# A graph LSTM on one core: moving the square roots of the normalization inside the table phase

## The edit

VectorE gets four buffers of normalized tiles instead of two and normalizes tile t + 4 at slot t. ScalarE takes a chunk's square root two tiles earlier (four for the first chunk in the loop, whose statistics now go three tiles to a slot instead of two). VectorE uses the root at slots that lie three and four after operation 0, where it was two and three. The indices of the second step are loaded right behind the inputs instead of behind the last table store.

```diff
@@ -16,6 +16,7 @@
 
 FORGET, INPUT, OUTPUT, CAND = range(4)
 ROOT_OPS = 6
+NORMED = 4
 FIRST_TILES = 4
 
 
@@ -109,6 +110,11 @@
                 (x_col if src == "x" else first_col)[t] = n_cols + t - t0
             chunk_cols.append(slice(n_cols if chunk_cols else 0, n_cols + t1 - t0))
             n_cols += t1 - t0
+
+        def rate(c):
+
+            return 3 if c == 2 else 2
+
         chunk_of = {(src, t): c for c, (src, t0, t1, _) in enumerate(STAT_CHUNKS) for t in range(t0, t1)}
         FIRST_CHUNK = 12
 
@@ -129,7 +135,7 @@
         moments = sb("moments", [P, n_cols, 2])
         var_eps, root, inv_root, newton, scale, shift = (
             sb(name, [P, n_cols]) for name in ("var_eps", "root", "inv_root", "newton", "scale", "shift"))
-        normed = sb("normed", [P, 2, dim])
+        normed = sb("normed", [P, NORMED, dim])
         feat = sb("feat", [P, 2, P])
 
         step_idx = sb("step_idx", [P, 2, n_tiles], I32)
@@ -250,6 +256,7 @@
                                  ).then_inc(idx_loaded[0], 16)
                     sp.dma_start(x_sb[0:tail, full_tiles, :], x[full_tiles * P:n_nodes, :]
                                  ).then_inc(x_loaded[len(x_chunks)], 16)
+            sp.dma_start(step_idx[:, 1, :], steps[1:2, :, :].rearrange("a p n -> p (a n)")).then_inc(idx_loaded[1], 16)
             sp.dma_start(w_hh_sb[:, :], w_hh_t).then_inc(weights_loaded, 16)
             sp.dma_start(w_lin_sb[:, :], w_lin_t).then_inc(weights_loaded, 16)
 
@@ -264,7 +271,7 @@
 
             def load_steps(i):
                 for s in range(2):
-                    if isinstance(i, int) and i == 0 and s == 0:
+                    if isinstance(i, int) and i == 0:
                         continue
 
                     wait_from_one(sp, rows_used, sched.full(i, sched.width * s) - sched.full_width)
@@ -348,7 +355,7 @@
             def transpose_tile(t, b, n):
                 pe.wait_ge(tile_normed, t + 1)
                 wait_from_one(pe, feat_ready, t - 1)
-                nc.tensor.transpose(ps[:, 2 + b, 0:n], normed[0:n, b, :], ident[0:n, 0:n]
+                nc.tensor.transpose(ps[:, 2 + b % 2, 0:n], normed[0:n, b, :], ident[0:n, 0:n]
                                     ).then_inc(tile_transposed, 1)
 
             def table_tile(t, k, n):
@@ -360,7 +367,7 @@
             def four_tiles(c):
                 last = isinstance(c, int) and c == full_tiles // 4 - 1
                 for k in range(4):
-                    transpose_tile(4 * c + k + 1, (k + 1) % 2, tail if last and k == 3 else P)
+                    transpose_tile(4 * c + k + 1, (k + 1) % NORMED, tail if last and k == 3 else P)
                     table_tile(4 * c + k, k, P)
 
             pe.wait_ge(ident_set, 2)
@@ -543,7 +550,8 @@
 
             take_roots(0)
             relu_tile(0, P)
-            roots_at = {0: 1} | {start + 8: c for c, (*_, start) in enumerate(STAT_CHUNKS) if start is not None}
+            roots_at = {0: 1} | {start + (t1 - t0) // rate(c): c
+                                 for c, (_, t0, t1, start) in enumerate(STAT_CHUNKS) if start is not None}
             for t in range(n_tiles):
                 if t + 1 < n_tiles:
                     relu_tile(t + 1, P if t + 1 < full_tiles else tail)
@@ -677,8 +685,8 @@
             def norm_tile(t):
                 n, col = (tail if t == full_tiles else P), x_col[t]
                 dve.wait_ge(scales_ready, chunk_of.get(("x", t), 0) + 1)
-                wait_from_one(dve, tile_transposed, t - 1)
-                nc.vector.tensor_scalar(normed[0:n, t % 2, :], x_sb[0:n, t, :], scale[0:n, col:col + 1],
+                wait_from_one(dve, tile_transposed, t - NORMED + 1)
+                nc.vector.tensor_scalar(normed[0:n, t % NORMED, :], x_sb[0:n, t, :], scale[0:n, col:col + 1],
                                         shift[0:n, col:col + 1], ALU.mult, ALU.add).then_inc(tile_normed, 1)
 
             def norm_first(f):
@@ -704,7 +712,7 @@
             row_moments("x", full_tiles)
             for op in range(ROOT_OPS + 1):
                 root_op(op, 0)
-            for t in range(2):
+            for t in range(FIRST_TILES):
                 norm_tile(t)
             chunk_here(1)
             for t in range(*STAT_CHUNKS[1][1:3]):
@@ -720,17 +728,19 @@
 
             normed_first = 0
             after = {}
-            for c, (*_, start) in enumerate(STAT_CHUNKS):
+            for c, (_, t0, t1, start) in enumerate(STAT_CHUNKS):
                 if start is not None:
-                    after |= {start + 5: ((0,), c), start + 7: ((1, 2), c), start + 8: ((3, 4, 5, 6), c)}
-            for t in range(2, n_tiles):
-                slot, pair = t - 2, []
-                norm_tile(t)
+                    done = start + -(-(t1 - t0) // rate(c)) - 1
+                    after |= {done: ((0,), c), done + 3: ((1, 2), c), done + 4: ((3, 4, 5, 6), c)}
+            for t in range(FIRST_TILES, n_tiles + 2):
+                slot, pair = t - FIRST_TILES, []
+                if t < n_tiles:
+                    norm_tile(t)
                 for c, (src, t0, t1, start) in enumerate(STAT_CHUNKS):
-                    if start is not None and start <= slot < start + (t1 - t0) // 2:
+                    if start is not None and start <= slot < start + -(-(t1 - t0) // rate(c)):
                         if slot == start:
                             chunk_here(c)
-                        pair = [(src, t0 + 2 * (slot - start) + e) for e in range(2)]
+                        pair = [(src, t0 + rate(c) * (slot - start) + e) for e in range(rate(c))]
                 for u in pair:
                     row_stats(*u)
                 for u in pair:
@@ -740,11 +750,11 @@
                         root_op(op, after[slot][1])
 
                 known = sum(t1 - t0 for c, (src, t0, t1, start) in enumerate(STAT_CHUNKS)
-                            if src == "first" and start is not None and slot > start + 8)
+                            if src == "first" and start is not None and slot > start + 9)
                 for f in range(normed_first, min(known, normed_first + (1 if pair else 2))):
                     norm_first(f)
                     normed_first += 1
-            for slot in sorted(s for s in after if s >= n_tiles - 2):
+            for slot in sorted(s for s in after if s >= n_tiles + 2 - FIRST_TILES):
                 for op in after[slot][0]:
                     root_op(op, after[slot][1])
```

## The program it belongs to

```python
x, src, dst, weights = ...            # x: 6250 x 128; 200000 edges = 6250 nodes x 32 steps
def _layernorm(x, axis=-1, eps=1e-05):
    m = jnp.mean(x, axis=axis, keepdims=True)
    v = jnp.var(x, axis=axis, keepdims=True)
    return (x - m) / jnp.sqrt(v + eps)

def step(carry, x_t):
    h, c = carry
    gates = x_t @ w_ih.T + h @ w_hh.T + b
    i, f, g, o = jnp.split(gates, 4, axis=-1)
    c = jax.nn.sigmoid(f) * c + jax.nn.sigmoid(i) * jnp.tanh(g)
    h = jax.nn.sigmoid(o) * jnp.tanh(c)
    return ((h, c), None)

h = jnp.maximum(_layernorm(x, axis=-1), 0.0)
seq = h[dst].reshape(n, deg, d)       # each node's 32 neighbours, one per step
h_last = lstm_last(seq, w_ih, w_hh, b_ih + b_hh)   # scan of step over the 32
out = x + h_last @ w_lin.T + b_lin
```

## The kernel as it stood

| what | value |
|---|---|
| median of 3 runs | 2012.62 us (2010.75 to 2012.9) |
| profiled execution, time | 2014.56 us |
| profiled execution, span | 2012.7 us |
| TensorE, busy share | 95% |
| VectorE, busy share | 68% |
| ScalarE, busy share | 72% |
| GpSimd, busy share | 74% |
| chain of work that ended last | GpSimd 46%, issue 20%, VectorE 12%, TensorE 10%, ScalarE 7%, DMA 3% |
| first table store issued, last one | 15.77 us, 74.4 us |
| pace of a tile where nothing stalls | 0.97 us |
| last statistics of the first step's rows begin | 76.97 us |
| granted TensorE clock, 75 to 100 us | 0.86 of full speed |
| landing of a gather from x, from the table (median) | 3.0 us, 3.6 us |

### One profiled run, no edit

The page is one execution under the profiler, slowest core; times in us unless marked ns, Lnnn a source line. Parts: engine busy times, 40 slices in busy tenths (PEclk is TensorE's granted clock), DMA queues, the critical chain, the costliest instruction groups (busy, mean ns, idle before and its releaser), DMA issues.

```text
span 2012.7 us, 34361 instructions
## 1 busy us (share of the span) xinstructions
PE 1909.2 (95%) x11166; PEld 1533.4 (76%) x11166; DVE 1375.7 (68%) x2408; ACT 1443.9 (72%) x2549; POOL 1487.2 (74%) x1574
## 2 busy tenths in 40 slices
PE   7899999999999999999999999999999999999998
PEld 2367888888887777777777777777777777777787
DVE  7787767677676666666666666666666666666665
ACT  4676777777777777777777777777777777777765
POOL 6577777777777777777777777777777777777774
PEclk9999999999999999999999999999999999999999
DMA  8666777777777777777777677776777677777776
GB/s 256 208 200 199 212 211 209 210 210 210 210 210 210 209 209 211 210 210 210 209 209 210 210 210 209 209 210 210 210 210 209 210 209 210 210 210 209 210 223 179
DMA packets 148011, 422.71 MB, mean 210 GB/s; under 512 B 30793, under 2 KB 43422, under 8 KB 147978
## 3 DMA queue, kind: packets, MB, share of 16 engines
q0 software_dynamic: 123136, 401.70, 67.3%
q1 hardware_dynamic: 24692, 20.34, 3.1%
q10 hardware_dynamic: 150, 0.27, 0.0%
HBM read 406.20 MB, written 16.00 MB: 210 GB/s over the span
## 4 chain that ended last, share of the span: by engine, by line
POOL 46%; issue 20%; DVE 12%; PE 10%; ACT 7%; DMA 3%; POOLq 1%; DVEq 0%; ACTq 0%; SPq 0%
POOL rows L333 46%; DVE cell L806 3%; PE ps L463 3%; ACT cell L567 3%; DVE input_part L791 3%; DVE h_lo L825 3%; ACT ps L561 3%; DMA rows<-gate_table,step_idx 3%; PE ps L357 1%; PE ps L475 1%; PE ps L476 1%; PE ps L477 1%; POOL tail_rows L318 1%; DVE ps L799 1%; ACT tanh_c L596 1%
## 5 line engine op out<-in xcount | busy, mean ns | idle before, releaser
L333 POOL DMA_INDIRECT rows<-gate_table,step_idx x1488 | 1410.4, 948 | 458.6 <-issue 435.3
L463 PEld LDWEIGHTS ps<-ident,rows 128*128 128x128 f32 x5952 | 674.7, 141 | 244.2 <-issue 150.8
L463 PE MATMUL ps<-ident,rows 128*128 128x128 f32 x5952 | 793.0, 275 | 66.9 <-DMA rows<-gate_table,step_idx 54.4
L561 ACT ACTIVATE ps<-ps,bias_cols 128x512 f32<-128x512 f32 (+1 forms) x1235 | 766.8, 636 | 97.0 <-PE ps L477 83.6
L475 PE MATMUL ps<-h_hi,w_hh_hi 128*128 128x512 f32 x1488 | 653.5, 439 | 0.0
L476 PE MATMUL ps<-h_lo,w_hh_hi 128*128 128x512 f32 x1488 | 588.8, 396 | 0.0
L477 PE MATMUL ps<-h_hi,w_hh_lo 128*128 128x512 f32 x1488 | 586.2, 394 | 0.0
L596 ACT ACTIVATE tanh_c<-cell 128x512 f32<-128x512 f32 (+1 forms) x416 | 252.1, 606 | 407.1 <-DVE cell L806 406.6
L820 DVE TENSOR_TENSOR ps<-ps,tanh_c 128x512 f32<-128x512 f32 x372 | 260.2, 699 | 275.4 <-ACT tanh_c L596 275.4
L799 DVE TENSOR_TENSOR ps<-ps,cell 128x512 f32<-128x512 f32 (+1 forms) x403 | 268.4, 666 | 197.5 <-ACT ps L561 197.5
L477 PEld LDWEIGHTS ps<-h_hi,w_hh_lo 128*128 128x128 f32 x1488 | 279.7, 188 | 69.1
(11 more groups left out here) (56 smaller groups left out, 391.4 us busy)
## 6 DMA issues: line engine op xcount, KB each, us to landing
rows<-gate_table,step_idx POOLq DMA_INDIRECT x1488, 3.6
gate_table<-rows SPq DMA_DIRECT2D x48, 256.0 KB
out<-x_sb SPq DMA_DIRECT2D x12, 256.0 KB
x_sb<-x SPq DMA_DIRECT2D x3, 768.0 KB, 9.1
step_idx<-steps SPq DMA_DIRECT2D x32, 24.5 KB, 2.9
rows<-x,step_idx POOLq DMA_INDIRECT x48, 3.0
x_sb<-x SPq DMA_DIRECT2D x1, 512.0 KB, 5.7
tail_rows<-gate_table,step_idx POOLq DMA_INDIRECT x32, 3.6
```

The lines of the kernel that those rows point to most:

```text
L333: pool.indirect_dma_start(rows[:, slot, j, :], None, table, bass.IndirectOffsetOnAxis(ap=step_idx[:, s, g * TPG + j:g * TPG + j + 1].bitca ...
L463: last = nc.tensor.matmul(ps[:, base + q, j * P:j * P + m], src[:, q * hid:(q + 1) * hid], ident[0:m, 0:m], start=(j == 0), stop=first_ste ...
L561: return nc.scalar.activation(bank, bank, ACT.Sigmoid, bias=bias_cols[:, q:q + 1])
```

## A guess before measuring

The prediction took the gathers from x to cap the first step's gain at 7.8 us; less 1.3 us for store waits this left 6.5 us, forecasting 2006.1 us, with 2003 to 2011 for 8 in 10.

## Timing with the edit

Change in run time: -0.49%.

The kernel after takes 2002.06 us (median of 6 runs, 2000.62 to 2003.94) against 2012.76 us before (6 runs, 2010.17 to 2013.96). The ratio is 0.9951, with a 95% interval of 0.9941 to 0.9961: 9.9 us faster, and between 7.8 and 11.9. The forecast was 2006.1 us, with 2003 to 2011.

A forecast was written before the change was run, and what follows sets the result against it.

The forecast's parts named there:

- the waits for roots: Table phase, about 14 to 75 us: VectorE's six waits for ScalarE's square root, 11.6 us in all, nearly all should go.
- two reasons together: Table phase: four tiles ahead and the root taken two tiles earlier remove nearly all of VectorE's 11.6 us of root waits.
- the first gather and the end of the first step both have to come earlier: After the table: the first step's end frees buffers GpSimd waits for, about 5 us together; the first gather was at 82.11.
- the sum 7.8 - 1.3 = 6.5 us: Whole kernel: the most the first step can win, 7.8 us, less 1.3 us for store waits, leaves a 6.5 us gain.
- the cap: First step: gathers from x end at 66.14, data land about 3 us later, statistics at 76.97; at most 7.8 us won.
- The second term: Table phase: 1.3 us taken off for waits on table stores, as ScalarE waited 1.3 us for stores before.
- The prediction's other side: Table phase: stores crowd the gathers from x, the table ends no earlier, TensorE's clock falls for longer, to 2018 us.
- loading the second step's indices early can only help: Ahead of the first gather from the table: loading these indices early can only help; no size given.

## Review

### Why the prediction was right in its path and wrong in its size

The main cause of the measured outcome: within the loop over the table's tiles VectorE no longer waits for ScalarE's square roots (8.0 us in five waits before, none after; with the roots behind the loop 11.6 and 3.4 us). So the phase, the first step and the first gather from the table all come earlier, and GpSimd's chain of gathers, which runs to the end, shifts by 9.4 to 9.5 us. Measured were 9.9 us (7.8 to 11.9). The forecast was 6.5.

- That the waits for roots would mostly go, and that the gain would reach the end: right. The prediction gave two reasons together: four tiles ahead cover the round trip, and the root is taken two tiles earlier. Each does most of it alone. With the roots' places moved alone, still two tiles ahead, the waits fell to 2.3 us and the kernel gained 8.8 us. With the depth alone, the places as they were, the waits within the loop fell to 2.5 us and it gained 9.5 us. In the profiles the last statistics of the first step came 6.4 and 6.2 us earlier in these two, and 9.2 us with the whole change. That the times lie closer together goes with TensorE's granted clock, which behind these statistics was 0.59 and 0.73 from 75 to 85 us with the whole change, but full up to 80 us with the places alone and full from 80 us on with the depth alone; its share is not shown.
- That the first gather and the end of the first step both have to come earlier, the first gather with some us in hand: right. When the first gather of the changed kernel was held back by 4.9 and 10.1 us, the time grew by 2.8 and 7.4 us, so about 2 to 3 us were in hand. When it was brought forward by 4.2 us, the time stayed (2001.57 us beside 2001.26).
- The step that failed is the sum 7.8 - 1.3 = 6.5 us, in both of its terms. The first is the cap: the prediction let the first step gain at most 7.8 us, since VectorE needs the last rows gathered from x, and it put their landing 3 us behind the end of the last gather instruction, at 69.1 us. The 3.0 us were the median from the start of an instruction, not from its end; that the last gather of the kernel before did land at 69.0 us, 3.8 us after its start, was luck. In the changed kernel it landed 2.7 us after its start, at 67.6 us, and the last statistics began at 67.75 us, 9.2 us earlier than before. That makes 1.4 us of the miss. Why it landed sooner is not shown, and it varies: in three other profiles of the same table phase (the two with the first gather held back, and one with ScalarE's first sigmoid ahead of its first tanh) VectorE waited 0.55 to 0.94 us for these rows and began at 68.3 to 68.8 us.
- The second term is the 1.3 us that were taken off the cap for waits on stores. Those waits did grow, from 1.3 to 4.6 us, and the last of them held VectorE up just ahead of the last statistics: ScalarE waited 1.17 us for a store, TensorE 1.54 us for ScalarE, VectorE 1.26 us for TensorE. But this ran beside the landing of the rows and not behind it; the one ended at 67.75 us, the other at 67.6. Of two waits side by side the later counts, not their sum. That makes 1.3 us more, and with 0.2 us that the first step won behind the statistics, the 2.9 us between 6.5 and 9.4.
- That a cap by the gathers of x is there at all: right. With eight row buffers instead of four the waits for stores were gone, but the last gather landed at 71.9 us, VectorE waited 5.6 us for it, and the kernel was slower than the changed one by 3.4 us (2007.53 us).
- The prediction's other side, stores that crowd the gathers from x so that the table ends no earlier, and a clock that falls for longer, didn't come with four buffers: all stores were issued 8.0 us earlier, and TensorE's granted clock from 75 to 100 us was 0.86, as before.
- That loading the second step's indices early can only help: it did nothing to the time. Alone it gave a ratio of 1.0002 (0.9993 to 1.0011); taken out of the changed kernel, 0.9952 against 0.9951, though the first gather then started at 75.87 us instead of 74.58.

### What to carry to other kernels

When one engine sends a small operation to another and needs the answer, either ask earlier and fetch it later, or keep enough finished work in hand; here each alone took most of the waits out of the loop and gave 8.8 and 9.5 us, both together 9.9. Before summing gains, find every condition that the next stage waits for, and cap the gain by the latest; a wait that runs beside the cap isn't subtracted from it. Take a landing time from the very transfer that matters, and count it from the same end as the profile does. More buffers for one stream can cost time where another stream on the same DMA engines is what the critical engine waits for.

### What the hardware showed that was not expected

- The last tile's store, 106 rows and 212 KB, kept the DMA engines at 0.11 to 0.15 busy from 68 to 73 us, as two of 16 would; split into 96 and 10 rows it let the first gather start at 70.38 us instead of 74.58.
- With eight 256 KB stores allowed in flight instead of four, the last gather of 64 KB from x landed at 71.9 us instead of 67.6, although the DMA engines were only 0.13 to 0.22 busy from 67 to 72 us.
- The table that ScalarE loads for the sigmoid also served the tanh: with the sigmoid first, one load of 1.28 us was left of two.
- Where two ends lie close together, a trace names only one of them: before the change the wait of 16.0 us ahead of the first gather was put down to the indices' load, and with that load moved away the wait was 16.7 us and was put down to the store issued just ahead of it.
- TensorE's granted clock behind the table phase differed between two executions of the same changed kernel: 0.59 and 0.73 from 75 to 85 us in one, 0.88 and 0.78 in the other. It fell after TensorE had stood idle (from 73.1 us in the first).
